# Cross attention and a gated feed-forward in one launch: row sums by two heads, maxima further ahead at the attention's end, the first output product moved into the attention

## The chip, the cores and the metric

The kernel runs on one core of a Trainium2 chip (trn2). A core has five engines that run their own instruction streams and wait for one another by semaphores: TensorE (PE; its weight loads are listed as PEld), VectorE (DVE), ScalarE (ACT), GpSimd (POOL) and SyncE (SP), which here only issues DMAs. The metric is the device time of one launch in microseconds (us), the median of several runs. Before the change it is 3091.47 us (3 runs, 3091.46 to 3092.13).

## The reference, cut to what matters

`x` and `ctx` are 8 x 1024 x 512 in fp32, all weights 512 x 512. There are 16 heads of 32.

```python
q, k, v = split(layernorm(x) @ Wq.T), split(ctx @ Wk.T), split(ctx @ Wv.T)
scores = einsum('bhqd,bhkd->bhqk', q, k) / sqrt(32)          # mask: all true
attn = softmax(scores)
x = x + merge(einsum('bhqk,bhkd->bhqd', attn, v)) @ Wo.T

y = layernorm(x)                                             # feed-forward over time
y_prev = y shifted by one row (a zero row first)
xr = mu_r * y + (1 - mu_r) * y_prev
xk = mu_k * y + (1 - mu_k) * y_prev
r = sigmoid(xr @ W_r.T)
out = x + r * (square(relu(xk @ W_k.T)) @ W_v.T)
```

## The kernel before

The program is three blocks, one after the other, each with its own code for the five engines and a meeting of all of them at its end: `project` (q, k and v), `attend`, and `finish` (output product, residual and feed-forward). Nothing is planned at run time: every engine does its instructions in the order in which the code writes them, and waits on counting semaphores.

**Precision.** Operands of the large products are split into a high and a low part, so a product of 128 x 512 is 12 matmuls (`products`, L79: four chunks of the depth, three pairs of parts). A group of 48 matmuls is a whole product of 512 x 512 by 512 rows.

**Attention.** The work is cut into 64 *halves* (NH): 8 batches x 4 groups of 4 heads x 2 halves of the 1024 queries. A half n has 32 *units* (U): unit u takes head u % 4 and the 128 keys of chunk u // 4. TensorE makes the score tile of a unit (128 keys x 512 queries, L715) into one of three score banks, ScalarE takes the exponential of it into `b_prob` (L827). The maxima that the exponentials need are found ahead of them: TensorE makes the same scores the other way round (L56, into four banks `b_m`), VectorE reduces each (L841), and once the 32 tiles of a half are done they are turned by a transpose (L758), split, and carried by two DMAs into the operand of the score matmuls (`max_set`). The list `fills` holds all these tiles and turns in order, `begin[n]` says where half n starts in it; `fills_at(n, u)` spreads them evenly over the units, 33 a half in the steady state, 19 in half 62 and none in half 63. The first unit of a half waits for the DMAs of its maxima.

Every eight units TensorE gathers the products with v (`gather`, L727, 32-column strips side by side, 16 matmuls in the trace for each two key chunks). The row sums of half n-1 are made in half n at unit 19 (`make_sums`, L739): GpSimd has by then added the `b_prob` of key chunks 0 to 5 head by head into `b_acc` (20 additions of 128x512, L800; `ADDED` = 6), and TensorE sums `b_acc` and chunks 6 and 7 over the keys with a block of ones: three parts, 8 matmuls in the trace each. ScalarE copies the sums out (L815), DMAs spread them (L646), VectorE inverts them (L860), a DMA stores them.

At the end of `attend` the output weights are turned in half 63 (`turn_wo`, L766), and VectorE divides and splits the first 512 rows' attention (L881 to L888), after the inverses of half 62 and before those of half 63.

**The last block** has 16 stages, one for 512 rows. A stage on TensorE is: k product (L79, `c_a`), the next stage's output product (`c_v`<-`q_first`,`pair`), r product, the turn of the next normalised rows (L1082), v product. Ahead of the first stage stand the output product of stage 0, mixed with the turns of the three feed-forward weights (L1060), which SyncE loads at the block's start; then residual, statistics, GpSimd's power (L1041), normalising (L1210), the turn of x, the mix of rows (L1222, L1227), ScalarE's splits (L1133). GpSimd divides the next stage's attention (`divide`, L1033), ScalarE makes the high part (`a_split`, L1122), GpSimd the low one (L1037).

## Time and profile before

| | |
|---|---|
| median of 3 runs | 3091.47 us |
| the profiled execution | 3090.01 us |
| its span, first to last instruction | 3088.2 us |
| PE busy | 3027.3 us (98%), 16048 matmuls |
| DVE busy | 2181.1 us (71%) |
| ACT busy | 1546.7 us (50%) |
| POOL busy | 1775.7 us (57%) |
| mean granted TensorE clock | 0.990 |
| costliest group of POOL (L800, 1024 additions) | 1275.3 us, 1290 ns each |

The span in 40 slices of 77 us (a digit is the busy share in tenths; PEclk is the granted TensorE clock in tenths):

```profile
PE   8999999999999999999999999999987999999999
...
POOL 0000001089999999999999999999971222222120
PEclk9999999989999999999999999999997999999999
```

The first eight slices are the projections, the next 22 the attention, the last ten the last block. Engines overlap, so busy times don't add up to the span; a matmul's length in the trace is that of its passage through the array, and the next one starts before it ends. Two matmuls of 512 columns start some 0.24 us apart.

### The profile page before, as it was taken

How to read it: one execution, taken by the hardware profiler on the slowest of the kernel's cores; microseconds unless marked ns; L12 is line 12 of the kernel's file. 1: busy time of each engine (PE TensorE's matmuls, PEld its weight loads, DVE VectorE, ACT ScalarE, POOL GpSimd, SP SyncE). 2: the span in 40 equal slices, each digit the busy share in tenths (PEclk: the TensorE clock that was granted, in tenths of full speed). 3: DMA queues.
4: the chain of work that ended last, by engine and by line, in shares of the span. 5: the costliest groups of instructions: out<-in, count | busy, mean ns of one | idle time of the engine just before them, and what ended most of it. 6: DMA issues, size and time to landing. Idle time of an engine off the chain costs nothing. (4 is left out here: it accounts for less than half of the span.)

```text
span 3088.2 us, 46782 instructions
## 1 busy us (share of the span) xinstructions
PE 3027.3 (98%) x16048; PEld 2001.0 (65%) x16048; DVE 2181.1 (71%) x3809; ACT 1546.7 (50%) x2886; POOL 1775.7 (57%) x1353
## 2 busy tenths in 40 slices
PE   8999999999999999999999999999987999999999
PEld 6888888755555555555555555555535888888887
DVE  5444445677777777777777777777746877877876
ACT  3222222156666666666666666666653433443442
POOL 0000001089999999999999999999971222222120
PEclk9999999989999999999999999999997999999999
DMA  6655555452323233232323232323213223223221
GB/s 223 215 190 211 196 197 204 160 149 71 98 71 94 74 87 81 76 92 73 92 70 94 68 95 71 98 71 98 61 40 109 69 94 109 78 85 109 89 74 55
DMA packets 209886, 331.15 MB, mean 107 GB/s; under 512 B 40058, under 2 KB 74898, under 8 KB 209714
## 3 DMA queue, kind: packets, MB, share of 16 engines
q1 hardware_dynamic: 209716, 329.01, 35.1%
q8 instruction: 91, 1.49, 0.2%
q14 instruction: 79, 0.65, 0.1%
HBM read 209.20 MB, written 118.10 MB: 106 GB/s over the span
## 5 line engine op out<-in xcount | busy, mean ns | idle before, releaser
L841 DVE TENSOR_REDUCE part_max<-b_m 128x1 f32<-128x512 f32 x2002 | 1231.7, 677 | 384.4 <-PE b_m L56 384.4
L800 POOL TENSOR_TENSOR b_acc<-b_acc,b_prob 128x512 f32<-128x512 f32 x1024 | 1275.3, 1290 | 0.0
L827 ACT ACTIVATE b_prob<-b_score 128x512 f32<-128x512 f32 x2048 | 1037.7, 625 | 260.8 <-PE b_score L715 144.4
L727 PE MATMUL b_out<-b_prob,b_v_in 128*32 128x512 f32 x4096 | 496.3, 602 | 1.0 <-ACT b_prob L827 1.0
L715 PE MATMUL b_score<-q_first,k_first 99*128 99x512 f32 x1024 | 422.8, 417 | 3.6 <-DMA q_first<-max_half 2.4
L715 PE MATMUL b_score<-b_q_stack,b_k_stack 99*128 99x512 f32 x1024 | 422.0, 418 | 4.4 <-DMA b_q_stack<-max_half 3.6
L56 PE MATMUL b_m<-b_k_stack,b_q_stack 97*128 97x512 f32 x1024 | 405.0, 401 | 0.0
L56 PE MATMUL b_m<-k_first,q_first 97*128 97x512 f32 x978 | 387.9, 402 | 0.0
L800 POOL TENSOR_TENSOR b_acc<-b_prob 128x512 f32<-128x512 f32 x256 | 320.7, 1288 | 90.5 <-ACT b_prob L827 90.5
L715 PEld LDWEIGHTS b_score<-b_q_stack,b_k_stack 99*128 99x128 f32 x1024 | 192.6, 189 | 184.5 <-issue 105.8
L715 PEld LDWEIGHTS b_score<-q_first,k_first 99*128 99x128 f32 x1024 | 194.2, 190 | 179.2 <-issue 106.6
L357 POOL TENSOR_TENSOR a_rstd<-a_variance,a_power 128x4 f32<-128x4 f32 x14 | 14.2, 1011 | 454.2 <-DVE a_variance L425 454.2
L727 PEld LDWEIGHTS b_out<-b_prob,b_v_in 128*32 128x32 f32 x4096 | 107.4, 109 | 240.9 <-issue 177.5
L56 PEld LDWEIGHTS b_m<-b_k_stack,b_q_stack 97*128 97x128 f32 x1024 | 194.9, 190 | 39.7 <-DVE part_max L841 15.2
L1037 POOL TENSOR_TENSOR pair<-whole,pair 128x2048 fp32r<-128x2048 f32 x15 | 73.3, 4888 | 241.5 <-ACT pair L1122 241.5
L56 PEld LDWEIGHTS b_m<-k_first,q_first 97*128 97x128 f32 x978 | 186.4, 191 | 37.6 <-DVE part_max L841 14.4
L79 PE MATMUL c_a<-c_xk,c_w 128*128 128x512 f32 x768 | 181.2, 396 | 12.7 <-ACT c_act_sq L1145 7.0
L79 PE MATMUL c_v<-q_first,pair 128*128 128x512 f32 x768 | 179.9, 393 | 6.8 <-DVEq L1171 6.8
L79 PE MATMUL a_p<-a_xT,a_w 128*128 128x512 f32 x768 | 184.5, 394 | 0.0
L79 PE MATMUL a_p<-a_w,a_cT 128*128 128x512 f32 x768 | 184.2, 393 | 0.0
L79 PE MATMUL a_p<-a_cT,a_w 128*128 128x512 f32 x768 | 179.3, 390 | 0.0
L79 PE MATMUL c_v<-c_w,c_kact 128*128 128x512 f32 x768 | 178.4, 391 | 0.0
(123 smaller groups left out, 3358.6 us busy)
## 6 DMA issues: line engine op xcount, KB each, us to landing
q_half<-a_q_out SPq DMA_DIRECT2D x32, 1024.0 KB, 6.1
k_half<-pair SPq DMA_DIRECT2D x32, 1024.0 KB, 5.4
q_first<-q_half SPq DMA_DIRECT2D x96, 256.0 KB, 4.6
k_first<-k_half SPq DMA_DIRECT2D x192, 128.0 KB
b_q_stack<-q_half SPq DMA_DIRECT2D x96, 256.0 KB, 4.5
b_k_stack<-k_half SPq DMA_DIRECT2D x192, 128.0 KB
a_x_in<-in_x_dram SPq DMA_DIRECT2D x16, 1024.0 KB, 7.5
a_c_in<-in_ctx_dram SPq DMA_DIRECT2D x16, 1024.0 KB, 5.5
```

What stands on the lines that cost most here:

```text
L56: return nc.tensor.matmul(bank[:], q_stack[0:STACK, t % 2, h, qt * P:(qt + 1) * P], k_stack[0:STACK, h, j * BLK:(j + 1) * BLK], start=True ...
L79: last = nc.tensor.matmul(out, stat(s, c), mov(m, c), start=n == 0, stop=n == 3 * C - 1)
L357: nc.gpsimd.tensor_tensor(rstd[:], variance[:], power[:], ALU.pow).then_inc(rstd_made, 1)
L715: nc.tensor.matmul(score[place(n, u) % RING][:], k_stack[p][0:STACK + 2, h, kc * P:(kc + 1) * P], q_stack[p][0:STACK + 2, n % 2, h, :], st ...
L727: last = nc.tensor.matmul(out_bank[h * DH:(h + 1) * DH, :], v_in[p][:, kc, h * DH:(h + 1) * DH], prob[kc][:, h, :], tile_position=(0, h * DH),
L800: nc.gpsimd.tensor_tensor(total[:, h, :], prob[0][:, h, :] if kc == 1 else total[:, h, :], prob[kc][:, h, :], ALU.add).then_inc(pool_added, 1)
L827: nc.scalar.activation(prob[kc][:, h, :], score[place(n, u) % RING][:], ACT.Exp).then_inc(read_out, 1)
L841: nc.vector.tensor_reduce(part_max[t % 2][:, col, j:j + 1], bank[:], mybir.AxisListType.X, ALU.max).then_inc(m_free, 1)
L1037: nc.gpsimd.tensor_tensor(a_half[1][:], a_in[:], a_half[0][:].bitcast(F32), ALU.subtract).then_inc(a_low, 1)
```

## The change

There are five edits.

- **Row sums.** GpSimd adds two heads in one instruction (`WIDE` = 2: 128x1024, 10 additions a half for chunks 1 to 5), and for halves 0 to 61 one more addition, over 128 of the 512 columns of chunk 6 for all four heads (`PARTLY`). TensorE's sums of chunk 6 start at column 128 in those halves. ScalarE's overwriting of `b_prob` waits for the matching counts. In half 62 GpSimd adds chunks up to 4, in half 63 up to 3; TensorE sums the others, and the last sums stand partly ahead of the last gather.
- **The ramp.** `begin[n]` moves by 1 to 10 tiles for halves 53 to 62 (`RAMP`), so halves 52 to 61 fill 34 entries, and half 62 only 9: one in each of units 0 to 7, the last turn at unit 13. The output weights are turned at units 16, 20, 24 and 28 of half 62. The four banks of the maxima are now one set of four, `v_bank`, that all three blocks share.
- **The first output product** and the residual of stage 0 are done at the end of `attend`; x's first 512 rows are loaded near its start (`x_first`).
- **Loads.** W_r is loaded in half 63, W_v at the start of the last block, ahead of the inverses and the attention of stage 1. There is one buffer `b_raw` in place of two.
- **The start of the last block** is written out apart from the loop: GpSimd divides stage 1's attention ahead of its first power; the weights' turns are spread over the turn of x, the k product's operands and the k product itself; in the first stage ScalarE's relus alternate with its splits for r.

```diff
@@ maxima_order
-    begin = [min(turned[n] + 1 + AHEAD - LAG, len(fills)) for n in range(NH)] + [len(fills)]
+    begin = [min(turned[n] + 1 + AHEAD - LAG + max(0, n + 2 + RAMP - NH), len(fills)) for n in range(NH)] + [len(fills)]
@@ attend
+        def added(n):
+            return ADDED if n < NH - 2 else ADDED - 1 - (n + 2 - NH)
+
+        def adds_before(n):
+            return min(n, NH - 2) * A + sum(STEPS * (added(t) - 1) for t in range(NH - 2, n))
+
         def fills_at(n, u):
             span = begin[n + 1] - begin[n]
+            if n == NH - 2:
+                if u == LAST_TURN:
+                    return range(len(fills) - 1, len(fills))
+                return range(begin[n] + u, begin[n] + u + 1) if u < span - 1 else range(0)
...
-                parts = [acc[n % 2]] + prob[ADDED:]
-                for k, part in enumerate(parts):
+                parts = [acc[n % 2]] + prob[added(n):]
+                if first == 0:
+                    pe.wait_ge(pool_added, adds_before(n + 1))
+                    pe.wait_ge(read_out, sums_place(n) - (RING - 1))
+                for k, part in list(enumerate(parts))[first:stop]:
+                    at = PARTLY if k == 1 and n < NH - 2 else 0
                     for h in range(HG):
-                        last = nc.tensor.matmul(bank[h * DH:(h + 1) * DH, :], ones_block[:], part[:, h, :],
+                        last = nc.tensor.matmul(bank[h * DH:(h + 1) * DH, at:BLK], ones_block[:], part[:, h, at:BLK],
...
+            singles = KC - added(NH - 1)
+            make_sums(NH - 1, 0, singles)
             gather(NH - 1, BLOCKS - 1)
-            make_sums(NH - 1)
+            make_sums(NH - 1, singles)
+            pe.wait_ge(wo_low, C)
+            pe.wait_ge(a_low, G)
+            for tt in range(TT):
+                products(nc, v_bank[tt][:], lambda s, c: a_half[s][:, c, tt * P:(tt + 1) * P],
+                         lambda s, c: wo[s][:, c, :]).then_inc(o_done, 1)
@@ attend, gpsimd
-                        nc.gpsimd.tensor_tensor(total[:, h, :], prob[0][:, h, :] if kc == 1 else total[:, h, :],
-                                                prob[kc][:, h, :], ALU.add).then_inc(pool_added, 1)
+                            pool.wait_ge(pool_added, adds_before(n) + (STEPS * (kc - 2) + step + 1))
+                        nc.gpsimd.tensor_tensor(total[:, heads, :], prob[0][:, heads, :] if kc == 1 else total[:, heads, :],
+                                                prob[kc][:, heads, :], ALU.add).then_inc(pool_added, 1)
+                if n < NH - 2:
+                    pool.wait_ge(read_out, place(n, ADDED * HG + HG - 1) + 1)
+                    pool.wait_ge(pool_added, n * A + A - 1)
+                    nc.gpsimd.tensor_tensor(total[:, :, 0:PARTLY], total[:, :, 0:PARTLY], prob[ADDED][:, :, 0:PARTLY],
+                                            ALU.add).then_inc(pool_added, 1)
@@ attend, vector, after the last inverse
+            dve.wait_ge(x_loaded, 16)
+            for tt in range(TT):
+                dve.wait_ge(o_done, tt + 1)
+                nc.vector.tensor_tensor(x_first[:, tt, :], v_bank[tt][:], x_first[:, tt, :], ALU.add).then_inc(x1_made, 1)
@@ finish, sync
-            sp.dma_start(w_in[1][:], weights[2].rearrange("(o p) c -> p o c", p=P)).then_inc(w_loaded[1], 16)
-            load_x(0, 0)
-            sp.dma_start(w_in[2][:], weights[3].rearrange("(o p) c -> p o c", p=P)).then_inc(w_loaded[2], 16)
+            sp.dma_start(w_in[2][:], weight_v.rearrange("(o p) c -> p o c", p=P)).then_inc(w_loaded, 16)
+            load_inverse(0, 1)
             load_a(0, 1)
+            sp.wait_ge(w_turned, 3 * C)
             load_x(0, 1)
-            sp.wait_ge(o_done, TT)
-            load_inverse(0, 1)
@@ finish, gpsimd
+            divide(1)
             raise_power(0)
             pool.wait_ge(mix_low, C)
-            divide(1)
@@ finish, scalar
+            def stage(n, ahead, begin=False):
+                if begin:
+                    for o in range(C):
+                        relu(n, o)
+                        if o == 1:
+                            weight_high(3 * C - 2)
+                            weight_high(3 * C - 1)
+                        mix_split(n, 1, range(o, o + 1))
+                    for o in range(C):
+                        square_high(n, o)
...
+            for m in range(C):
                 weight_high(m)
+            a_split(1)
             turned_copy(0)
-            mix_split(0, 0)
-            mix_split(0, 1)
-            with act.Fori(0, NB * B - 1) as n:
+            for c in range(C):
+                mix_split(0, 0, range(c, c + 1))
+                weight_high(C + c)
+            for m in range(2 * C, 2 * C + 2):
+                weight_high(m)
+            stage(0, True, begin=True)
+            with act.Fori(1, NB * B - 1) as n:
```

GpSimd at the end of the attention and the start of the last block, before (a row is one or more like instructions in the order of the program; `whole` and `pair` are the attention of a stage and its parts, `c_rstd` is the power):

```order
L800 TENSOR_TENSOR b_acc<-b_prob 128x512 x4
L800 TENSOR_TENSOR b_acc<-b_acc,b_prob 128x512 x16
L800 TENSOR_TENSOR b_acc<-b_prob 128x512 x4
L800 TENSOR_TENSOR b_acc<-b_acc,b_prob 128x512 x16
...
L1027 MEMSET c_power 128x4
L1041 TENSOR_TENSOR c_rstd<-c_variance,c_power 128x4
L1033 TENSOR_TENSOR whole<-whole,pair 128x2048
```

And now:

```order
L839 TENSOR_TENSOR b_acc<-b_prob 128x1024 x2
L839 TENSOR_TENSOR b_acc<-b_acc,b_prob 128x1024 x8
L844 TENSOR_TENSOR b_acc<-b_acc,b_prob 128x4x128
L839 TENSOR_TENSOR b_acc<-b_prob 128x1024 x2
L839 TENSOR_TENSOR b_acc<-b_acc,b_prob 128x1024 x6
L839 TENSOR_TENSOR b_acc<-b_prob 128x1024 x2
L839 TENSOR_TENSOR b_acc<-b_acc,b_prob 128x1024 x4
...
L1071 MEMSET c_power 128x4
L1077 TENSOR_TENSOR whole<-whole,pair 128x2048
L1085 TENSOR_TENSOR c_rstd<-c_variance,c_power 128x4
```

Twenty additions of 128x512 became ten of 128x1024 and one of 128x4x128, the last two halves have 8 and 6, and the division (`whole<-whole,pair`) stands ahead of the power.

TensorE in half 63 from its row sums of half 62 into the last block, before:

```order
L739 MATMUL b_score<-b_acc,b_ones_block 32x512 x4
L739 MATMUL b_score<-b_prob,b_ones_block 32x512 x8
L715 MATMUL b_score<-b_q_stack,b_k_stack 128x512 x8
L727 MATMUL b_out<-b_prob,b_v_in 32x512 x8
L715 MATMUL b_score<-b_q_stack,b_k_stack 128x512 x4
L727 MATMUL b_out<-b_prob,b_v_in 32x512 x8
L739 MATMUL b_score<-b_acc,b_ones_block 32x512 x4
L739 MATMUL b_score<-b_prob,b_ones_block 32x512 x8
...
L79 MATMUL c_v<-q_first,pair 128x512 x12
L1060 MATMUL c_a<-ident,o_nat 128x128 x8
```

And now, from the eight units behind those sums on (`v` is the shared set of banks, `b_out` the gather's bank):

```order
L742 MATMUL b_score<-b_q_stack,b_k_stack 128x512 x8
L754 MATMUL b_out<-b_prob,b_v_in 32x512 x8
L742 MATMUL b_score<-b_q_stack,b_k_stack 128x512 x4
L769 MATMUL b_score<-b_acc,b_ones_block 32x512 x4
L769 MATMUL b_score<-b_prob,b_ones_block 32x512 x12
L754 MATMUL b_out<-b_prob,b_v_in 32x512 x8
L769 MATMUL b_score<-b_prob,b_ones_block 32x512 x4
L80 MATMUL v<-q_first,pair 128x512 x48
...
L1102 MATMUL c_t<-ident,o_nat 128x128 x8
L1102 MATMUL c_a<-ident,o_nat 128x128 x8
L1117 MATMUL c_t<-ident,c_xn 128x128 x16
```

The last sums have four probability parts (x12 and x4) in place of two and stand around the gather, and 48 matmuls of the output product follow inside the attention; the last block begins with the turns of W_k and then of x.

## Rows read from the trace of the kernel before

**Rows 1.** Busy by engine: us, busy (instructions), clock, DMA share, GB/s
```profile
1400.00:1700.00 300.00, 300.00 (x1757) 159.27 (x1749) 231.89 (x414) 197.70 (x391) 286.54 (x231) 1.00 0.32 86
```

**Rows 2.** Timeline, TensorE, half 61: start, length, instruction, in one half
```profile
2230.53 0.40 PE L715 MATMUL b_score<-q_first,k_first 99*128 99x512 f32 x1
2230.77 0.40 PE L56 MATMUL b_m<-b_k_stack,b_q_stack 97*128 97x512 f32 x1
...
2234.23 1.04 PE L739 MATMUL b_score<-b_acc,b_ones_block 128*32 128x512 f32 x8
2235.09 1.90 PE L739 MATMUL b_score<-b_prob,b_ones_block 128*32 128x512 f32 x16
```

**Rows 3.** Timeline, GpSimd, halves 59 to 61
```profile
2171.87 5.01 POOL L800 TENSOR_TENSOR b_acc<-b_prob 128x512 f32<-128x512 f32 x4 [1.22 <-ACT b_prob L827]
...
2198.02 5.01 POOL L800 TENSOR_TENSOR b_acc<-b_prob 128x512 f32<-128x512 f32 x4 [1.24 <-ACT b_prob L827]
2202.98 19.91 POOL L800 TENSOR_TENSOR b_acc<-b_acc,b_prob 128x512 f32<-128x512 f32 x16
```

**Rows 4.** The page's groups: busy, mean ns, idle before
```profile
L1037 POOL TENSOR_TENSOR pair<-whole,pair 128x2048 fp32r<-128x2048 f32 x15 | 73.3, 4888 | 241.5 <-ACT pair L1122 241.5
```

**Rows 5.** Timeline, TensorE, from the end of half 62 into the last block
```profile
2269.18 0.47 PE L715 MATMUL b_score<-b_q_stack,b_k_stack 99*128 99x512 f32 x1
...
2274.30 2.36 PE L715 MATMUL b_score<-b_q_stack,b_k_stack 99*128 99x512 f32 x4 [3.59 <-DMA b_q_stack<-max_half]
...
2288.96 3.62 PE L727 MATMUL b_out<-b_prob,b_v_in 128*32 128x512 f32 x16
...
2298.75 1.92 PE L727 MATMUL b_out<-b_prob,b_v_in 128*32 128x512 f32 x16
...
2306.54 1.90 PE L739 MATMUL b_score<-b_prob,b_ones_block 128*32 128x512 f32 x16
2315.23 5.10 PE L79 MATMUL c_v<-q_first,pair 128*128 128x512 f32 x12 [6.79 <-DVEq L1171]
```

**Rows 6.** Busy by engine, 5 us in half 63, columns as in rows 1
```profile
2290.00:2295.00 5.00, 5.00 (x39) 1.10 (x28) 0.00 (x0) 0.00 (x0) 5.00 (x5) 0.76 0.00 0
```

**Rows 7.** Timeline, ScalarE, half 63
```profile
2295.72 4.02 ACT L827 ACTIVATE b_prob<-b_score 128x512 f32<-128x512 f32 x8
2301.21 2.07 ACT L827 ACTIVATE b_prob<-b_score 128x512 f32<-128x512 f32 x4 [1.47 <-PE b_score L715]
```

**Rows 8.** Timeline, VectorE, half 63
```profile
2299.56 7.20 DVE L881 TENSOR_TENSOR whole<-whole,pair 128x512 f32<-128x512 f32 x2
```

**Rows 9.** Timeline, the DMA queue of SyncE, last block
```profile
2314.95 0.40 SPq L1011 DMA_DIRECT2D c_act_sq<-in_L_ffn_W_r_dram  x1
...
2384.63 1.83 SPq L985 DMA_DIRECT2D pair<-inverse_rows  x4
```

**Rows 10.** DMA issues from 2270 to 2330 us: KB each, us to landing
```profile
c_act_sq<-in_L_ffn_W_r_dram SPq DMA_DIRECT2D x1, 1024.0 KB, 5.2
c_mixed<-in_L_ffn_W_v_dram SPq DMA_DIRECT2D x1, 1024.0 KB, 10.1
```

**Rows 11.** Timeline, GpSimd, last block
```profile
2338.43 1.02 POOL L1041 TENSOR_TENSOR c_rstd<-c_variance,c_power 128x4 f32<-128x4 f32 x1 [23.37 <-DVE c_variance L1207]
...
2391.60 4.60 POOL L1033 TENSOR_TENSOR whole<-whole,pair 128x2048 f32<-128x2048 f32 x1 [2.22 <-DMA pair<-inverse_rows]
```

**Rows 12.** Timeline, VectorE, last block
```profile
2339.49 1.91 DVE L1210 TENSOR_SCALAR c_xn<-c_x,c_moments,c_rstd 128x512 f32<-128x512 f32 x4 [1.21 <-POOL c_rstd L1041]
```

**Rows 13.** Timeline, TensorE, last block
```profile
2320.17 1.03 PE L1060 MATMUL c_a<-ident,o_nat 128*128 128x128 f32 x8
...
2351.03 7.07 PE L79 MATMUL c_a<-c_xk,c_w 128*128 128x512 f32 x24 [5.72 <-DVE c_xk L1232]
2365.07 8.49 PE L79 MATMUL c_a<-c_xk,c_w 128*128 128x512 f32 x24 [6.97 <-ACT c_act_sq L1145]
...
2408.47 11.04 PE L79 MATMUL c_a<-c_xk,c_w 128*128 128x512 f32 x48
```

More of the change, by code:

```diff
@@ L37 @@
 AHEAD = 14
+RAMP = 10
 def maxima_order():
@@ L123, in project @@
         mask_row = sb("mask_row", [B, L], F32R)
-        x_in = [sb(f"x_in{j}", [P, TT, D]) for j in range(NB)]
+        x_in = [x_first, sb("x_in1", [P, TT, D])]
         c_in = [sb(f"c_in{j}", [P, TT, D]) for j in range(NB)]
@@ L904, in sem @@
             return ctx.enter_context(nc.semaphore("c_" + name))
-        wo, a_in, a_half, _, _, mus, _ = first_stage
-        x1 = [sb(f"x1_{j}", [P, TT, D]) for j in range(NB)]
+        wo, a_in, a_half, _, _, mus, _, _, x_first = first_stage
+        x1 = [x_first, sb("x1_1", [P, TT, D])]
         xn = sb("xn", [P, TT, D])
@@ L969, in finish @@
         block = ctx.enter_context(nc.Block())
-        w_bank = a_bank + t_bank
-        def later_turns(tt):
-            return range(C * tt, C * tt + C) if tt < 3 else range(0)
+        w_bank = t_bank + a_bank + v_bank + t_bank + t_bank
         @block.sync
@@ L1083, in turn @@
                     last.then_inc(turned, 1)
-            def stage(n, ahead):
+            def stage(n, ahead, begin=False):
                 pe.wait_ge(mix_low, n * (2 * C) + C)
@@ L1090, in stage @@
                              lambda s, c: xk[s][:, c, :]).then_inc(k_done, 1)
+                    if begin and o == 1:
+                        for m in range(3 * C - 2, 3 * C):
+                            pe.wait_ge(w_low, m - 1)
+                            turn_weight(m)
                 if ahead:
@@ L1104, in stage @@
                              lambda s, c: wv[s][:, c, :]).then_inc(v_done, 1)
-            attention_out(0, 0)
-            pe.wait_ge(w_low, 3 * C)
+            pe.wait_ge(loaded[1], 16)
+            for m in range(C):
+                turn_weight(m)
+            pe.wait_ge(w_low, 2)
             turn(0)
-            with pe.Fori(0, NB * B - 1) as n:
+            for m in range(C, 2 * C):
+                turn_weight(m)
+            pe.wait_ge(t_free, 2 + C)
+            pe.wait_ge(w_loaded, 16)
+            for m in range(2 * C, 2 * C + 2):
+                turn_weight(m)
+            pe.wait_ge(w_low, C)
+            stage(0, True, begin=True)
+            with pe.Fori(1, NB * B - 1) as n:
                 stage(n, True)
@@ L1128, in turned_copy, with mix_split @@
                     nc.scalar.activation(xT[:, c, 1:1 + BLK], t_bank[c % 2][:], ACT.Copy).then_inc(t_free, 1)
-            def mix_split(n, k):
-                for c in range(C):
+            def mix_split(n, k, chunks=range(C)):
+                for c in chunks:
                     act.wait_ge(mix_made, n * (2 * C) + (k * C + c + 1))
@@ L1189, in residual @@
                 n = NB * i + j
-                dve.wait_ge(x_loaded[j], i * 16 + 16)
-                for tt in range(TT):
-                    dve.wait_ge(o_done, n * TT + (tt + 1))
-                    nc.vector.tensor_tensor(x1[j][:, tt, :], v_bank[tt][:], x1[j][:, tt, :], ALU.add).then_inc(v_free, 1)
-                    if isinstance(n, int) and n == 0:
-                        for m in later_turns(tt):
-                            weight_low(m)
+                begin = isinstance(n, int) and n == 0
+                if not begin:
+                    dve.wait_ge(x_loaded[j], i * 16 + 16)
+                    for tt in range(TT):
+                        dve.wait_ge(o_done, n * TT + (tt + 1))
+                        nc.vector.tensor_tensor(x1[j][:, tt, :], v_bank[tt][:], x1[j][:, tt, :], ALU.add).then_inc(v_free, 1)
                 for tt in range(TT):
@@ L1292, in _ @@
             mix(0, 0)
+            for m in range(C, 2 * C + 2):
+                weight_low(m)
             mix(0, 1)
+            for m in range(2 * C + 2, 3 * C):
+                weight_low(m)
             carry(0)
@@ L1322, in block_program @@
         whole = ctx.enter_context(nc.sbuf_tensor("whole", [P, C, BLK], F32))
+        x_first = ctx.enter_context(nc.sbuf_tensor("x_first", [P, TT, D], F32))
+        v_bank = [ctx.enter_context(nc.psum_tensor(f"v{k}", [P, BLK], F32)) for k in range(TT)]
         mus = [ctx.enter_context(nc.sbuf_tensor(f"mu{k}", [P, C], F32)) for k in range(2)]
@@ L1325, in block_program @@
         inverse_of = inverse_rows.ap().rearrange("(b g j) h t -> b j h g t", g=G, j=NB)
-        first_stage = ([q_first[:, s, :, :] for s in range(2)], whole, pair, attended_of, inverse_of, mus, (mu_r, mu_k))
+        first_stage = ([q_first[:, s, :, :] for s in range(2)], whole, pair, attended_of, inverse_of, mus, (mu_r, mu_k), x,
+                       x_first)
         with ExitStack() as scope:
```

139 lines of the change are left out of this document (80 added, 59 removed).

## The prediction, made before the changed kernel was run

> **What bounds the kernel now.** I read the busy shares by stage first, then the timelines of single engines. In the middle of the attention TensorE is busy all 300 of 300 us at clock 1.00, and GpSimd 286.5 of them [rows 1]; the reader should see that nothing else stands at the wall, and that GpSimd has little air. A half of the attention (32 score tiles of one group of heads) lasts 26.15 us: so far apart are two first additions of GpSimd, which idles only 1.22 to 1.24 us in between [rows 3]. Then the end: TensorE stands from 2269.65 to 2274.30, until the last maxima have come back by DMA; the last row sums end at 2308.44 and the last block's first product starts only at 2315.23 [rows 5]. In the last block, begun at 2314.95 [rows 9], the first k product comes at 2351.03 and the second stage's at 2408.47, though a stage holds only four groups of 48 matmuls of 11.04 us [rows 13]. So there are three places: 62 halves at TensorE's pace, the ramp at the attention's end, and the start of the last block.
>
> **The change part by part.** All terms are against the profiled execution: 3090.01 us, span 3088.2; the runs' median is 3091.47, 1.46 more, which I add at the end.
>
> 1. Row sums. One part of a row sum takes 0.86 us (2234.23 to 2235.09, [rows 2]): 8 matmuls on four column strips, two passes over 512 columns. GpSimd now adds 128 of the columns of one part, so that part streams 384: 0.86 x 128/512 = 0.215 us less per half, in 62 halves 13.3 us. TensorE has no idle time there, so I count all of it; the ends are 0 (should another engine take over) and -13.3. **-13.3**
>
> 2. GpSimd's bill for it. Before, 20 additions in 24.87 us (2198.02 to 2222.89, [rows 3]), 1.245 each. Now 10 additions over two heads, one of 512 elements, and a wait of that one on its predecessor. A two-head addition is not in the trace. Above it is bound by two single ones, 2.49; below by the line from 512 elements (1.25) to the 2048 of a 4.60 us addition [rows 11], 2.37, and 4.89 for another [rows 4] gives 2.46. I take 2.40, nearest the faster row, and 0.1 for the wait: 24.0 + 1.25 + 0.1 = 25.35 us, against a half of 25.93. It fits with 0.6 us to spare, at the upper end (26.25) it does not: rival A. **0**
>
> 3. Ten maxima tiles move from half 62 into halves 52 to 61, one each. A tile costs TensorE 0.24 us (2230.53 to 2230.77, [rows 2]): +2.4 there. In half 62 their absence gives back little, since ScalarE then sets the pace: I take 0.4, ends 0 and 2.4. VectorE has room (231.9 of 300 us busy, [rows 1]). **+2.0**
>
> 4. The stall before half 63. The last maxima now leave TensorE at unit 13 of half 62, with 18 units, over 9 us, still ahead; the way back (transpose, split, DMA) is the 4.65 us of the stall itself [rows 5], which go. What is late next is ScalarE's exponentials, already counted. **-4.65**
>
> 5. Half 63. Its row sums of half 62 take one part more on TensorE (0.86); the last ones take two more, but four parts now run while ScalarE ends its last units, and the order comes out even (+0.1). GpSimd's 6 additions (14.4 us) end well before they are asked for. **+0.95**
>
> 6. The clock. Without maxima tiles TensorE works at ScalarE's pace: 8 exponentials take 4.02 us and the next 8 start 5.49 us after the first [rows 7], and TensorE's part of those 8 units is some 2 us. In half 63 of before one such stretch was followed by 3.62 us for a group of 16 matmuls, the next by 1.92 [rows 5], and the granted clock of 2290 to 2295 was 0.76 [rows 6], a part of it at 1.2 GHz. The level costs 1.7 us where it hits such a group. Before had two hits (one from the stall that goes); over a unfilled stretch about twice as long I take two. **+0.6**, ends -2.8 and +8.
>
> The Trainium skill, TensorE: Matmul & The Clock Gate (Part 1: The HAM clock gate), puts it the hard way round: the half rate is the default and activity lifts it. By that rule taking tiles out of halves 62 and 63 invites the lower level for longer than two hits; taken to its end that is rival B.
>
> 7. The join of the two blocks. Before, 2308.44 to 2314.95 = 6.5 us went into copy, DMA, reciprocal, DMA. Now the 48 matmuls of the first output product (11.04, as any such group, [rows 13]) follow the last sums at once, over that chain, then one residual addition and the block's end (0.7 + 0.4): 12.2 us. This needs the divided attention ready in time. Before it was late, as VectorE's first two multiplications took 7.20 us [rows 8] beside GpSimd's additions; now GpSimd, with 6 additions of 2.4 us in this half, has ended by then. If the chain is late all the same, up to those 7.2 us come back. **+5.7**
>
> 8. Block start to first k product. Before 36.1 us. Removed: product, weight turns and residual ahead of the statistics. Added: GpSimd divides the second half stage's attention before it raises the power, so the norm waits for DMAs. Three MB stand in one queue: Wv 5.2 us (as Wr landed), inverses 7.0 alone (2384.63 to 2391.60, [rows 9, 11]), less the 2.75 that a DMA costs beside its 2.45 per MB (5.2 and 10.1 for the first and third MB, [rows 10]) = 4.2, attention 2.45: 11.9. Then division 4.6, power 1.0 [rows 11], normalising 1.9 [rows 12]: 19.4. From there to the k product 9.6 as before (2341.40 to 2351.03, [rows 12, 13]), and three weight copies of 0.6 between ScalarE's splits: 1.8. Sum 30.8; TensorE's six weight turns (about 1 us each, [rows 13]) lie beside it. Ends: 26 (DMAs in parallel) and 35 (turns at half clock in the way). **-5.3**
>
> 9. First k product to second. Before 57.4 us, with TensorE waiting 6.97 us on ScalarE in the middle and 8.49 for its next 24 matmuls instead of 5.5 [rows 13]. Now the division of the next attention is over, ScalarE's big split too, and its relus stand between the r splits. TensorE's work: 4 x 11.04 + 1.8 for x's turn + two weight turns 1.7 = 47.7. Ends 47.7 and 57.4; I take it all, because r's operand is needed only 22 us after k's first. **-9.7**
>
> The Trainium skill, SBUF — State Buffer (Who interferes with whom), says that a VectorE instruction with two SBUF inputs and a GpSimd one that reads SBUF exclude each other for a whole instruction. Rows 8 show it. It speaks against step 9, as GpSimd's subtraction now starts exactly with the first k product; by the rule VectorE's r mix starts some 4.6 us late, which those 22 us cover, so the sum stays.
>
> Sum: -13.3 + 2.0 - 4.65 + 0.95 + 0.6 + 5.7 - 5.3 - 9.7 = -23.7. 3090.0 - 23.7 = 3066.3, with 1.46: **3068 us**.
>
> **Rivals.** A, GpSimd becomes the bound. For it: 286.5 of 300 us busy now, and the upper price of step 2, 26.25 us against 25.93. Its lag would grow 0.32 us a half, 20 us in 62; TensorE asks for the sum 11 us after GpSimd ends it (2222.89 to 2234.23, [rows 2, 3]), so 9 to 11 are left: 3078. Against: half the instructions must save something.
> B, slower than before: TensorE's clock stays at 1.2 GHz from unit 8 of half 62 through the first output product. Units hide under ScalarE, but eight gathers cost 1.7 each (13), the sums of halves 61 to 63 10, the product 11: +34, so 3102. It decides from 14 hits of 1.7 us on, which eat the 23.7. Against: the group at full speed at 2298.75 [rows 5] after such a stretch.
> C, the last block gains little: relus behind r splits behind a blocked VectorE, so that TensorE waits in the first stage nearly as before: step 9 gives 3 instead of 9.7: 3075. For it: ScalarE now has 24 instructions in one strict row there.
> D, the DMAs land sooner or the turns hide wholly: step 8 gives 10: 3063.
>
> **How the numbers follow.** Forecast 0.65, A 0.09, B 0.03, C 0.15, D 0.08. The range takes in A, C and D with most of their width: 3060 to 3079. A measurement here tells 0.2%, 6.2 us, from none. Forecast, C and D are all beyond it, A nearly always; within it and above I leave 0.03 and 0.04, B and what I don't see.
>
> **What would show it.** Right: first additions of GpSimd 25.9 us apart with idle time of 0.3 to 0.8 before them; sums' middle part at 0.65; no wait for the maxima's DMA before half 63; the first output product right behind the last sums; the second stage's k product 47 to 49 us after the first. Wrong: GpSimd without idle time and TensorE or ScalarE waiting on b_acc (A); TensorE's clock under 0.7 over halves 62 and 63 (B); TensorE waiting on ScalarE between the first k products (C). If TensorE's half stays above 26.1 us though TensorE never waits, step 1 is wrong.

## The result: 3071.4 us, and the profile after

The changed kernel takes 3071.39 us (median of 4 runs, 3069.73 to 3071.88) beside 3091.47 before (4 runs, 3088.95 to 3092.13). The ratio is 0.9938, with a 95% interval of 0.9925 to 0.995. The profiled execution took 3070.95 us, its span is 3069.2. Forecast were 3068 and the range 3060 to 3079.

The page of the kernel after: busy times by engine, slices of 77 us, and the groups of GpSimd's additions and of half the score matmuls (busy, mean ns of one, idle time before them).

```profile
PE 3012.7 (98%) x16072; PEld 2001.7 (65%) x16072; DVE 2151.0 (70%) x3808; ACT 1508.9 (49%) x2857; POOL 1747.0 (57%) x769
...
PE   8999999989999999999999999999996999999999
...
POOL 0000001069999999999999999999962122122120
PEclk9999999989999999999999999999998999999999
...
L839 POOL TENSOR_TENSOR b_acc<-b_acc,b_prob 128x1024 f32<-128x1024 f32 x506 | 1189.2, 2391 | 0.0
...
L742 PE MATMUL b_score<-q_first,k_first 99*128 99x512 f32 x1024 | 422.3, 416 | 7.8 <-DMA q_first<-max_half 6.6
...
L839 POOL TENSOR_TENSOR b_acc<-b_prob 128x1024 f32<-128x1024 f32 x128 | 302.8, 2386 | 83.4 <-ACT b_prob L873 77.6
```

TensorE has lost 14.6 us of work and is still the engine at the wall. The row of L742 holds what the prediction had not priced: 6.6 us of waiting for one DMA.

I cut both spans at the same instructions. A half is counted from ScalarE's copy of the gather (`b_raw`) in one half to the same copy one half later; the first and the last pieces are cut at TensorE's matmuls.

| stretch | before | after | difference | forecast (step) |
|---|---|---|---|---|
| start to first score | 622.13 | 623.90 | +1.77 | 0 |
| first score to the gather copy in half 1 | 32.78 | 36.59 | +3.81 | 0 |
| 51 halves | 1332.73 | 1320.99 | -11.74 | |
| ten halves of the ramp | 261.05 | 263.19 | +2.14 | |
| half 62 | 30.96 | 24.59 | -6.37 | the last three: -15.95 (1, 3, 4) |
| rest of half 63, to the last sums | 28.79 | 29.55 | +0.76 | +1.55 (5, 6) |
| join of the blocks | 6.51 | 12.36 | +5.85 | +5.7 (7) |
| block start to first k product | 36.08 | 31.33 | -4.75 | -5.3 (8) |
| first to second k product | 57.44 | 46.91 | -10.53 | -9.7 (9) |
| the rest | 679.75 | 679.75 | 0.00 | 0 |

Sum -19.1. The three lines of the attention's body come to -15.97 and the last block's two to -15.28 in place of -15.0; what the forecast lacked stands in the first two lines. That the body's three lines meet their forecast of -15.95 is luck in part: by the prediction's own terms they should be -11.0, +0.25 and -5.3, so the first and the third gave 0.8 and 1.1 more and the second 1.9 less.

**The start.** The first line is not the change. TensorE's first twelve-matmul products, before:

```profile
21.65 3.01 PE L79 MATMUL a_p<-a_xT,a_w 128*128 128x512 f32 x12
...
25.29 2.98 PE L79 MATMUL a_p<-a_xT,a_w 128*128 128x512 f32 x12
```

And after:

```profile
22.28 3.96 PE L80 MATMUL a_p<-a_xT,a_w 128*128 128x512 f32 x12
...
26.88 3.00 PE L80 MATMUL a_p<-a_xT,a_w 128*128 128x512 f32 x12
```

In the kernel after, the first product still runs slowly for a part of its length, and the second starts 1.59 us later; 1.77 us is the delay at the first score, 600 us on. The twelve traces of this case (before, after and the ten experiments) fall into two groups: in seven the second product starts at 25.3 to 25.7 us and the first score at 622.1 to 622.8, in five at 26.6 to 27.5 and at 623.5 to 624.3. Kernels with the same code there stand in both groups, e1 in the first and the changed kernel in the second. So TensorE reached its full speed earlier in some executions than in others, and this line is chance.

**The steady state.** GpSimd and TensorE in the kernel after (start, length, instruction, in brackets the idle time before it and its releaser); they answer to [rows 3] and [rows 2].

```profile
1413.39 4.73 POOL L839 TENSOR_TENSOR b_acc<-b_prob 128x1024 f32<-128x1024 f32 x2 [0.97 <-ACT b_prob L873]
1418.08 18.82 POOL L839 TENSOR_TENSOR b_acc<-b_acc,b_prob 128x1024 f32<-128x1024 f32 x8
1437.04 1.28 POOL L844 TENSOR_TENSOR b_acc<-b_acc,b_prob 128x512 f32<-128x512 f32 x1
1439.30 4.74 POOL L839 TENSOR_TENSOR b_acc<-b_prob 128x1024 f32<-128x1024 f32 x2 [0.97 <-ACT b_prob L873]
...
1423.02 1.04 PE L769 MATMUL b_score<-b_acc,b_ones_block 128*32 128x512 f32 x8
1423.88 1.69 PE L769 MATMUL b_score<-b_prob,b_ones_block 128*32 128x384 f32 x16
```

A half is 1439.30 - 1413.39 = 25.91 us long, and GpSimd still idles 0.97 of it. Eight two-head additions take 18.82 us, 2.35 each. The 16 matmuls of the two probability parts take 1.69 us in place of 1.90 [rows 2].

**The early wait.** SyncE's DMA queue and the first score of half 1 on TensorE, after:

```profile
636.56 2.13 SPq L720 DMA_DIRECT2D x_first<-in_x_dram  x1
642.63 1.18 SPq L654 DMA_DIRECT2D q_first<-max_half  x2
...
654.12 0.79 PE L742 MATMUL b_score<-q_first,k_first 99*128 99x512 f32 x1 [6.64 <-DMA q_first<-max_half]
```

And before:

```profile
640.86 1.18 SPq L633 DMA_DIRECT2D q_first<-max_half  x2
...
648.14 0.79 PE L715 MATMUL b_score<-q_first,k_first 99*128 99x512 f32 x1 [2.43 <-DMA q_first<-max_half]
```

The 1 MB load of x is issued 6 us ahead of the two small DMAs that carry the maxima of half 1. They are on their way from 642.63 to 654.12, 11.5 us; before it was 7.3. TensorE waits 4.2 us longer, once. Over all traces, first score to gather copy takes 36.6 to 38.5 us in the six with the three early loads (x and two weights), 32.8 to 33.0 in the three with two, and 27.5 to 27.6 in the three with none.

**The attention's end and the last block.** TensorE, after, answering to [rows 5] and [rows 13]:

```profile
2270.40 2.45 PE L742 MATMUL b_score<-b_q_stack,b_k_stack 99*128 99x512 f32 x5 [0.31 <-ACT b_prob L873]
...
2287.25 3.59 PE L754 MATMUL b_out<-b_prob,b_v_in 128*32 128x512 f32 x16
...
2297.74 1.07 PE L769 MATMUL b_score<-b_prob,b_ones_block 128*32 128x512 f32 x8
2298.74 11.19 PE L80 MATMUL v<-q_first,pair 128*128 128x512 f32 x48
...
2342.50 5.69 PE L80 MATMUL c_a<-c_xk,c_w 128*128 128x512 f32 x24 [2.15 <-issue]
...
2348.82 5.70 PE L80 MATMUL c_a<-c_xk,c_w 128*128 128x512 f32 x24
2354.35 11.05 PE L80 MATMUL v<-q_first,pair 128*128 128x512 f32 x48
2365.24 11.09 PE L80 MATMUL c_a<-c_w,c_xr 128*128 128x512 f32 x48
```

No DMA wait is left before half 63, the output product follows the last sums at once, and from the first k product on the groups of 48 stand one behind the other. GpSimd, after, in the last block (answers to [rows 11]), and the DMA issues of 2270 to 2330 (answers to [rows 10]):

```profile
2325.47 4.49 POOL L1077 TENSOR_TENSOR whole<-whole,pair 128x2048 f32<-128x2048 f32 x1 [14.20 <-DMA whole<-attended]
2329.92 1.02 POOL L1085 TENSOR_TENSOR c_rstd<-c_variance,c_power 128x4 f32<-128x4 f32 x1
```

```profile
c_x<-in_L_ffn_W_v_dram SPq DMA_DIRECT2D x1, 1024.0 KB, 6.2
pair<-inverse_rows SPq DMA_DIRECT2D x4, 256.0 KB, 7.9
whole<-attended SPq DMA_DIRECT2D x1, 1024.0 KB, 11.4
```

### The profile page after: what moved, and what is told of

Its sections match the earlier page's. It is cut to its first block and busy times, and to the rows that moved or that the text cites. A ratio compares the mean times of both kernels' runs of the same rounds, so it can differ in the third digit from the quotient of the medians.

```text
span 3069.2 us, 45726 instructions
## 1 busy us (share of the span) xinstructions
PE 3012.7 (98%) x16072; PEld 2001.7 (65%) x16072; DVE 2151.0 (70%) x3808; ACT 1508.9 (49%) x2857; POOL 1747.0 (57%) x769
## 5 line engine op out<-in xcount | busy, mean ns | idle before, releaser
L887 DVE TENSOR_REDUCE part_max<-v 128x1 f32<-128x512 f32 x2002 | 1230.8, 678 | 358.5 <-PE v L57 358.5
L839 POOL TENSOR_TENSOR b_acc<-b_acc,b_prob 128x1024 f32<-128x1024 f32 x506 | 1189.2, 2391 | 0.0
L742 PE MATMUL b_score<-q_first,k_first 99*128 99x512 f32 x1024 | 422.3, 416 | 7.8 <-DMA q_first<-max_half 6.6
L742 PE MATMUL b_score<-b_q_stack,b_k_stack 99*128 99x512 f32 x1024 | 421.0, 417 | 1.4 <-ACT b_prob L873 1.3
L57 PE MATMUL v<-b_k_stack,b_q_stack 97*128 97x512 f32 x1024 | 405.5, 402 | 0.1
L57 PE MATMUL v<-k_first,q_first 97*128 97x512 f32 x978 | 387.8, 402 | 0.0
L839 POOL TENSOR_TENSOR b_acc<-b_prob 128x1024 f32<-128x1024 f32 x128 | 302.8, 2386 | 83.4 <-ACT b_prob L873 77.6
L742 PEld LDWEIGHTS b_score<-q_first,k_first 99*128 99x128 f32 x1024 | 194.2, 190 | 179.8 <-issue 106.5
L742 PEld LDWEIGHTS b_score<-b_q_stack,b_k_stack 99*128 99x128 f32 x1024 | 192.2, 188 | 181.0 <-issue 105.3
L57 PEld LDWEIGHTS v<-b_k_stack,b_q_stack 97*128 97x128 f32 x1024 | 194.8, 190 | 43.9 <-DVE part_max L887 18.8
L57 PEld LDWEIGHTS v<-k_first,q_first 97*128 97x128 f32 x978 | 186.3, 191 | 39.8 <-DVE part_max L887 16.0
L80 PE MATMUL v<-a_w,a_cT 128*128 128x512 f32 x768 | 184.4, 394 | 0.0
L80 PE MATMUL v<-c_w,c_kact 128*128 128x512 f32 x768 | 178.4, 391 | 0.0
L80 PE MATMUL c_a<-c_w,c_xr 128*128 128x512 f32 x768 | 177.4, 390 | 0.0
```

The source lines that it names most:

```text
L57: return nc.tensor.matmul(bank[:], q_stack[0:STACK, t % 2, h, qt * P:(qt + 1) * P], k_stack[0:STACK, h, j * BLK:(j + 1) * BLK], start=True ...
L80: last = nc.tensor.matmul(out, stat(s, c), mov(m, c), start=n == 0, stop=n == 3 * C - 1)
L742: nc.tensor.matmul(score[place(n, u) % RING][:], k_stack[p][0:STACK + 2, h, kc * P:(kc + 1) * P], q_stack[p][0:STACK + 2, n % 2, h, :], st ...
L839: nc.gpsimd.tensor_tensor(total[:, heads, :], prob[0][:, heads, :] if kc == 1 else total[:, heads, :], prob[kc][:, heads, :], ALU.add).the ...
L887: nc.vector.tensor_reduce(part_max[t % 2][:, col, j:j + 1], bank[:], mybir.AxisListType.X, ALU.max).then_inc(m_free, 1)
```

## The experiments

All are compared with the kernel before on the same chip (medians there: 3091.51 of 11 runs for e1 to e4, 3091.43 of 9 for e5 to e8, 3090.32 of 7 for e9 and e10). A difference between two versions from different chips is uncertain by about as much as these medians differ, 1.1 us; where it matters, lengths from the traces stand beside it. Unless said otherwise an edit is made to the changed kernel.

### The row sums: e7, e2, e3, e6

**e7**, the kernel before with the new row sums alone (`WIDE` = 2, `PARTLY` = 128, and the waits that belong to them).

> The kernel before with the new row sums alone (two heads at a time, 128 columns of chunk 6 on GpSimd in halves 0 to 61), without ramp, moved product or moved loads. Theory: 0.22 us less in each of 62 halves, 13.3 to 14 us in all, 3077.5 to 3078.5, and half 0 stays at about 32.8 us as no load was added. Rival: part of the changed kernel's 25.90 us a half comes from something else (its shared banks); then this kernel's halves are longer than 25.90 us.

Measured: 3078.24 us (3077.5 to 3079.2), ratio 0.9958 (0.9941 to 0.9974), -13.2.

**e2**, no columns for GpSimd:

```diff
-        A = STEPS * (ADDED - 1) + 1
+        A = STEPS * (ADDED - 1)
-        PARTLY = BLK // 4
+        PARTLY = 0
...
-                if n < NH - 2:
+                if PARTLY and n < NH - 2:
```

> GpSimd's one addition over 128 columns is left out and TensorE sums all 512 columns of chunk 6 again; two-head additions, ramp and the rest stay. Theory: TensorE's columns alone make the gain of the halves: each of 62 goes back from 25.90 to 26.12 us, +13.3 us, 3084.7. Rival: part of the 0.22 us a half comes from the two-head additions (fewer instructions and semaphores); then less than 10 us are lost. GpSimd's idle time per half should rise from 1.45 to about 2.9 us.

Measured: 3083.98 us (8 runs, 3081.41 to 3086.75), ratio 0.9976 (0.9965 to 0.9987), 12.6 us more than the changed kernel. The halves are 26.11 us long, as before the change, and GpSimd idles 2.3 to 2.6 us in each: the wider additions alone give TensorE nothing, they make the room.

**e3**, more columns:

```diff
-        PARTLY = BLK // 4
+        PARTLY = 224
```

> GpSimd adds 224 of the 512 columns of chunk 6 in place of 128, TensorE sums 288. Theory: TensorE saves 96 columns more, 0.16 us a half, 10.0 us in 62 halves: 3061.4. GpSimd's part grows by 4 x 96 elements at 2.3 ns, 0.88 us, inside its 1.45 us of idle time: half 25.74 us, GpSimd idle about 0.4. Rival: GpSimd cannot start earlier than the half's fifth exponential and its last addition waits on its predecessor, so it becomes the bound: halves of 25.9 us or more, no gain or a loss.

Measured: 3060.79 us (3059.84 to 3061.76), ratio 0.9901 (0.9885 to 0.9918). Halves of 25.74 us; 96 columns more took 0.16 us, as 0.86 x 96/512 says. GpSimd in the steady state of e3:

```profile
1430.94 2.12 POOL L844 TENSOR_TENSOR b_acc<-b_acc,b_prob 128x896 f32<-128x896 f32 x1
1433.08 4.75 POOL L839 TENSOR_TENSOR b_acc<-b_prob 128x1024 f32<-128x1024 f32 x2
1437.77 18.83 POOL L839 TENSOR_TENSOR b_acc<-b_acc,b_prob 128x1024 f32<-128x1024 f32 x8
1456.75 2.12 POOL L844 TENSOR_TENSOR b_acc<-b_acc,b_prob 128x896 f32<-128x896 f32 x1
```

The 0.97 of idle time is gone, and its cycle of 25.8 us is just TensorE's.

**e6**, the same additions one head at a time:

```diff
-        WIDE = 2
+        WIDE = 1
```

> GpSimd adds head by head again (20 additions of 512 elements, 1.245 us each) and keeps the addition over 128 columns. Theory: merging is what makes room for it (18.8 us for 8 two-head additions is 2.35 each, against 2.49 for two single ones). Without it GpSimd needs 24.9 + 1.25 + 0.15 for the waits = 26.3 us against TensorE's 25.9: its 0.4 us a half first use up its lead of some 11 us, then it is the bound: halves of 25.9 us at first, 26.3 later, 10 to 15 us slower than the changed kernel, 3081 to 3086. Rival: the lead lasts to the end (lag under 0.2 us a half) and the time stays within 2 us of 3071.4.

Measured: 3081.33 us (6 runs, 3079.36 to 3082.48), ratio 0.9967 (0.9954 to 0.9979). This is rival A, made true. GpSimd's busy time hides it (298.4 of the 300 us from 800 and 298.1 of those from 1700); the lengths of the halves show it: the first 26 last 25.90 us each, the later ones up to the ramp 26.29. GpSimd needs 26.30 from the start (1790.22 to 1816.52 below, and 26.29 at 817 us), and loses 0.39 a half to TensorE until its slack of some 10 us is spent. Then the row sums wait: weight loads and matmuls of TensorE, e6, 1700 to 2000 us, and GpSimd's rows there.

```profile
L769 PEld LDWEIGHTS b_score<-b_acc,b_ones_block 128*32 128x32 f32 x88 | 1.7, 108 | 12.3 <-POOL b_acc L844 12.3
...
L769 PE MATMUL b_score<-b_acc,b_ones_block 128*32 128x512 f32 x88 | 11.7, 605 | 2.3 <-POOL b_acc L844 2.2
...
1790.22 1.27 POOL L844 TENSOR_TENSOR b_acc<-b_acc,b_prob 128x512 f32<-128x512 f32 x1
1791.45 5.01 POOL L839 TENSOR_TENSOR b_acc<-b_prob 128x512 f32<-128x512 f32 x4
1796.42 19.96 POOL L839 TENSOR_TENSOR b_acc<-b_acc,b_prob 128x512 f32<-128x512 f32 x16
1816.52 1.27 POOL L844 TENSOR_TENSOR b_acc<-b_acc,b_prob 128x512 f32<-128x512 f32 x1
```

### The early load: e1

The load of `x_first` moved behind the DMAs of half 3:

```diff
-            sp.dma_start(x_first[:], x_of[0, 0:BLK, :].rearrange("(t p) c -> p t c", p=P)).then_inc(x_loaded, 16)
...
+                if n == 3:
+                    sp.dma_start(x_first[:], x_of[0, 0:BLK, :].rearrange("(t p) c -> p t c", p=P)).then_inc(x_loaded, 16)
```

> The load of x's first 512 rows (1 MB) moves from ahead of the first half's DMAs to behind those of half 3; nothing else changes. Theory: in the changed kernel that load stands ahead of the maxima's DMAs in the queue, so they land later and TensorE waits longer for half 1 (first exponential's wait 7.3 us in place of 3.1; half 0 took 36.6 us in place of 32.8). Then half 0 comes back to about 32.8 us and the time falls by about 3.8 us, to 3067.6. Rival: the longer half 0 has another cause (the weights' 2 MB, or chance of one execution), and the time stays at 3071.4 within 1 us. The projection's 1.8 us of delay should stay by the first theory if it lies in the shared banks, and vary from run to run if it is chance.

Measured: 3066.4 us (3063.51 to 3067.96), ratio 0.992 (0.9904 to 0.9937). TensorE, e1:

```profile
648.55 0.80 PE L743 MATMUL b_score<-q_first,k_first 99*128 99x512 f32 x1 [2.36 <-DMA q_first<-max_half]
```

The wait is back at 2.36, first score to gather copy at 32.97. So the position of the load in SyncE's queue is the cause, and it is the changed kernel's own loss of 3.6 to 3.8 us. The rest of the 5.0 between the medians is within their spread; the profiled executions are 7.4 apart, as e1's has 1.4 us less at the start and one slow gather of 1.7 less in half 63.

### The ramp: e5

```diff
-RAMP = 10
+RAMP = -2
-        LAST_TURN = 13
-        WO_BEHIND = (16, 20, 24, 28)
+        LAST_TURN = 23
+        WO_BEHIND = (24, 26, 28, 30)
```

> The changed kernel without the ramp: 33 entries in each half to 61, 19 in half 62, one a unit from unit 0 to 17, the last turn at unit 23, the output weights' turns at units 24, 26, 28 and 30. Theory: the ramp is not what removes the stall ahead of half 63, the place of the last turn is; and a tile more in a half costs more than its 0.24 us on TensorE (halves 52 to 61 took 26.3 us in place of 25.9, 0.4 each), as VectorE's reductions run behind in the fuller stretches. Then halves 52 to 61 take 259.0 us in place of 263.2, half 62 about 25.0 in place of 24.6, and the time falls by 3 to 4 us, to 3068. Rival: the ten tiles cost as much in half 62 as before it, or the maxima come too late for half 63: half 62 at 27 us or more and no gain.

Measured: 3068.18 us (3066.19 to 3068.74), ratio 0.9922 (0.9905 to 0.9939), 3.2 less than with the ramp. The ten halves take 259.09 us in place of 263.19, half 62 takes 25.50 in place of 24.59, and no wait for the maxima's DMA comes back: the last turn at unit 23 leaves eight units, and these are enough. The ramp thus costs 4.1 and returns 0.9. Of the 4.1, 2.4 are the ten tiles. TensorE's weight loads show a further sign, the ones for maxima tiles between 1985 and 2240 us, after (idle time last):

```profile
L57 PEld LDWEIGHTS v<-b_k_stack,b_q_stack 97*128 97x128 f32 x183 | 34.7, 189 | 10.5 <-DVE part_max L887 5.5 <-DVE max_half L894 0.2
...
L57 PEld LDWEIGHTS v<-k_first,q_first 97*128 97x128 f32 x134 | 25.4, 190 | 7.5 <-DVE part_max L887 3.9 <-DVE max_half L894 0.2
```

They wait 9.4 us for VectorE's reductions to free a bank, against 4.7 in the same stretch before. That the missing 1.7 us come from there is likely, but was not tested apart.

### The start of the last block: e4

GpSimd raises the power first and divides stage 1's attention behind it; ScalarE's split of that attention stands after the weights' last part:

```diff
-            divide(1)
             raise_power(0)
             pool.wait_ge(mix_low, C)
+            divide(1)
...
                             weight_high(3 * C - 1)
+                            a_split(1)
...
-            a_split(1)
             turned_copy(0)
```

> In the last block GpSimd raises the power of stage 0 first and divides stage 1's attention only behind the first operand of k; ScalarE's big split of it moves behind the third group of weights. Theory: the norm waited for 3 MB of DMAs and a division of 4.5 us that it does not need (power 18.8 us after the block's start, variance at 4.4). Then the first k product comes 18 to 20 us after the block's start in place of 31.3, and the time falls by 11 to 13 us, to 3059. Rival: the weights' turns, the DMA of W_v or the later division take the place of the wait: the k product comes at 25 us or later, or the first stage grows from 46.9 us by as much, and the time falls by less than 6 us.

Measured: 3061.07 us (3059.64 to 3063.99), ratio 0.99 (0.9883 to 0.9916), -10.3 against the changed kernel, a little less than the 11 to 13 expected. Block start to first k product fell from 31.33 to 17.30, so the whole price of the division's place was 14 us. In the changed kernel the variance is ready 4.6 us after the block's start and the power starts at 18.8: 9.7 us of this are the rest of the DMA wait shown above, 4.5 the division itself. In e4 GpSimd raises the power 0.15 us behind the variance. 2.9 came back in the next stretch. TensorE, GpSimd and VectorE, e4:

```profile
2347.09 11.20 PE L80 MATMUL v<-q_first,pair 128*128 128x512 f32 x48 [2.52 <-POOL pair L1081]
...
2332.50 4.64 POOL L1077 TENSOR_TENSOR whole<-whole,pair 128x2048 f32<-128x2048 f32 x1 [11.53 <-DVE c_xk L1308]
2342.48 4.55 POOL L1081 TENSOR_TENSOR pair<-whole,pair 128x2048 fp32r<-128x2048 f32 x1 [5.35 <-ACT pair L1173]
...
2342.95 4.63 DVE L1308 TENSOR_TENSOR c_xr<-c_mixed,c_xr 128x512 fp32r<-128x512 f32 x1 [1.75 <-ACT c_xr L1184]
```

The output product now waits 2.52 us for the attention's low part. VectorE's subtraction, 0.68 us alone, lasts 4.63 while GpSimd's, begun 0.5 us earlier, runs, and ends just behind it (2347.58 and 2347.03): the exclusion of two-input instructions that the Trainium skill tells of (SBUF — State Buffer, Who interferes with whom) is what this row shows, here beside a product that waits anyway.

### Together: e8, e9, e10

**e8** is e3 and e4 with all three early loads (x, and the two weights that stood ahead of it in the queue, W_o and W_k) behind half 3, and `a_split(1)` right after the first relu:

```diff
-            load_weights(sp, weights[:2], nat, loaded)
...
+                if n == 3:
+                    load_weights(sp, weights[:2], nat, loaded)
...
                         relu(n, o)
+                        if o == 0:
+                            a_split(1)
```

> The changed kernel with x's first rows and both early weights loaded behind half 3, 224 columns on GpSimd, the power ahead of the division, and ScalarE's big split right behind its first relu. Theory: the parts add up, as they lie in different places: loads -4 to -6 us, columns -10, power -12.5 (the first stage without its 2.5 us wait of the output product on GpSimd's subtraction): 3071.4 - 28 = 3043, between 3041 and 3046. Rival: with the halves at 25.74 us GpSimd's idle time is gone and the end of the attention waits for its last additions, or the earlier split makes a relu late: above 3047.

Measured: 3039.57 us (3039.24 to 3040.11), ratio 0.9832 (0.9815 to 0.9848), 1.4 below the range expected. Against the changed kernel by stretch: first score to gather copy -9.0 (27.58), 61 halves -8.0, to the k product -14.0, k to k +1.5, start -1.4. The first of these is where the surprise lies. With x alone moved it was 32.97; the two weights, which delayed the maxima in the kernel before too, cost another 5.4, though TensorE waited only 2.36 us for them. Busy by engine, columns as in [rows 1], of e1 and of e8 in and around the start of half 1:

```profile
648.00:656.00 8.00, 7.45 (x27) 3.69 (x28) 2.77 (x4) 2.94 (x6) 4.96 (x3) 0.58 0.27 62
```

```profile
640.00:656.00 16.00, 16.00 (x92) 8.62 (x91) 13.97 (x25) 11.31 (x23) 15.86 (x7) 1.00 0.28 74
```

With the wait, the granted clock of these 8 us is 0.58, so most of them pass at 1.2 GHz, the lower level; at full speed the same cycles would take 8 x 0.58 = 4.6 us. Of the 3.4 us between, 0.3 fall into the wait's last 0.55 us, which are within these 8, and cost nothing; that leaves 3.1 beside the wait's 2.4, in sum 5.5 against 5.4 measured. In e8 there is neither. Half 3 pays 1.5 for the three loads (27.27 in place of 25.75), 1.30 of it a wait of TensorE for a DMA, at clock 1.00.

The +1.5 between the k products has a cause of its own. VectorE's four normalisings for the next stage and GpSimd's division, e8:

```profile
2338.72 6.26 DVE L1285 TENSOR_SCALAR c_xn<-c_x,c_moments,c_rstd 128x512 f32<-128x512 f32 x4 [1.12 <-POOL c_rstd L1086]
...
2340.11 4.58 POOL L1078 TENSOR_TENSOR whole<-whole,pair 128x2048 f32<-128x2048 f32 x1 [1.43 <-DMA pair<-inverse_rows]
```

And in e9, below, with the same code there:

```profile
2335.21 1.92 DVE L1285 TENSOR_SCALAR c_xn<-c_x,c_moments,c_rstd 128x512 f32<-128x512 f32 x4 [1.12 <-POOL c_rstd L1086]
```

In e8 the division starts 1.39 us behind the first normalising, the fourth one ends only after it, and TensorE's turn of these rows comes 1.5 us late. In e9 it starts 1.44 us behind, and there the division is the longer one (4.92 us) and TensorE loses nothing. A few hundredths of a microsecond decide it; e10 went as e8.

**e9** is e8 without the ramp, the edit of e5.

> The combined version without the ramp: halves 52 to 61 get 33 entries as all others, the last turn of the maxima comes at unit 23 of half 62 and the output weights are turned behind it. If the ramp is only a cost here, the saving is that of the same edit made alone on the changed kernel (3071.4 to 3068.2, 3.2 us): 3036.4 us, range 3035 to 3038. If the version with power first needs the early maxima (half 63 must not wait), it shows a wait of up to 4.65 us before half 63 and 3039 to 3041.

Measured: 3036.33 us (3035.06 to 3038.19), ratio 0.9828 (0.9811 to 0.9844). The runs of e8 and e9 don't overlap. Ten halves 257.61 against 261.69, half 62 25.35 against 24.44: -3.2 in sum, which is the ramp's part. The medians differ by 3.2 too, but between them also stand the two chips (1.1 us in the kernel before) and the 1.5 us above, so the lengths are what shows it. It is the fastest of all versions, 35 us below the changed kernel.

**e10** is e8 with `PARTLY` = 256.

> The combined version with 256 in place of 224 columns of key chunk 6 added by GpSimd. If GpSimd's half is a plain sum (2.35 for each of ten additions, 2.12 x 1024/896 = 2.4 for the last one and 0.15 for its wait: 26.05 us) against TensorE's 25.69, its lag grows 0.36 us a half; the 9 to 11 us of slack last some 28 halves, and the other 34 run at 26.05: half lengths of 25.69 first and 26.05 later, in sum +9.6 -1.5 = +8 us, 3047 (range 3043 to 3050). The rival, that GpSimd simply keeps up (waits between engines give room): 3038.

Measured: 3041.67 us (3040.56 to 3044.23), ratio 0.9846 (0.9829 to 0.9862), below the range expected. The mechanism came as expected, its size not: 28 halves of 25.69, then 25.98, GpSimd's own pace. Up to the ramp that is +3.4 us against e8, not +8. I had let 34 halves be 0.3 longer, but those of the ramp were at 26.1 already, so only 23 count, at 0.24 each. So near 224 columns the two engines are even, and both neighbours (128, 256) are slower.

## Why the prediction was right, and where its sum was not

The time lies 3.4 us above the forecast and within the range. Between the profiled executions the sum is 4.6 us off (-19.1 for -23.7); the 1.46 us that the prediction added for the median were 0.44 after. No rival came. Step by step:

1. **Row sums, -13.3.** Right. e7 gives -13.2, e2 12.6 us for the columns, and a half is 0.21 (e2) to 0.23 us (before) shorter, forecast 0.215.
2. **GpSimd's bill, 0.** Right. A two-head addition takes 2.35, just below the lower bound of 2.37; GpSimd idles 0.97 where 0.6 was forecast. Had the upper price held, e6 shows the outcome: 26.3 us a half and +9.9, the mechanism and nearly the time of rival A.
3. **Ten tiles, +2.0.** Mis-sized: +3.2 by e5. In the ten halves they cost 4.1 in place of 2.4, in half 62 they returned 0.9 in place of 0.4.
4. **The stall, -4.65.** Right, a little small: from e7 to e5 half 62 fell by 5.3 (30.83 to 25.50), and no row has the wait. The gather behind the stall was slow as well (2.98 us at 2276.59 before, in place of 1.92), which the step left out. But it was the earlier last turn that did it, not the ramp.
5. **Half 63, +0.95.** Right: without a slow gather the stretch takes 27.9 us after (four traces), and 28.8 less the one hit's 1.7, 27.1, before: +0.8.
6. **The clock, +0.6.** Not worked out soundly, and measured 0: two hits against two would be 0, two against the one that stays +1.7, and +0.6 is neither. Both profiled executions have one hit in this stretch, others of these kernels none or three, so the 0 is chance too. By the rule that the prediction cites from the Trainium skill (TensorE: Matmul & The Clock Gate, Part 1: The HAM clock gate) rival B was open. The trace does not bear it out: the granted clock of 2287 to 2291 was 0.57 and of the next 7 us 1.00, so it stayed at single hits.
7. **The join, +5.7.** Right, +5.85.
8. **Block start to k product, -5.3.** Measured -4.75, but by two errors that cancel: the attention landed 14.3 us after the block's start, not 11.9, and what follows the power took 11.6, not 13.3. The step asked whether this order gains on the old one, not what the wait in it was worth: 14 us of these 31 were to be had (e4), less the 2.9 that came back.
9. **k to k, -9.7.** Right, -10.5: four groups and the turns with 0.3 us of waits. The 4.6 us that the prediction let VectorE's r mix start late by the Trainium skill's rule (SBUF — State Buffer, Who interferes with whom) were some 1.1: while GpSimd's subtraction ran (2342.62 to 2347.24), VectorE mostly had the weights' low parts to make, and only its next two instructions were held (2.02 us at 2345.90; the same two took 0.98 in e9's next stage).

**What the sum lacks** is a term for the load of x: moved to the attention's start, it is in none of the nine steps. It cost 3.6 (e1) to 3.8 us (against before), as a longer wait for the small DMAs behind it. The profile had the clue: TensorE already waited 2.43 us there in the kernel before. The other 1.8 us, ahead of the first score, is the chance shown under "The start": 1.8 of the 4.6 us by which the sum is off.

## What to carry to other kernels

A load put early "where there is room" has a place in a queue: look at what small DMA stands behind it and who waits for that one, and put bulk loads behind it. Where two engines share a running sum, split it so finely that both cycles are equal, and judge by the length of each period over the whole run, since slack hides the bound for dozens of periods. Of each instruction put ahead of another on one engine, ask not only whether it pays, but what it waits for.

## What the runs showed of the hardware

- A GpSimd addition of 128x1024 over two heads takes 2.35 us, two of 128x512 take 2.50 (19.96 for 16), and one of 128x896 2.12: each instruction less saves 0.15 us.
- Two small DMAs behind three loads of 1 MB in one queue came 11.5 us after their issue, behind two 7.3 us; with all three moved away TensorE does not wait for them at all (e8).
- A wait of 2.4 us cost more than itself (e1): the granted clock of 648 to 656 us, from its last 0.55 us on, was 0.58, some 3.1 us lost; one of 1.30 us in half 3 of e8 was followed by 1.00.
- At the start TensorE's first full-speed product came earlier or later by chance, and the first score, 600 us on, with it: 622.1 to 622.8 us in seven traces, 623.5 to 624.3 in five.
- Four VectorE normalisings of 128x512 took 6.26 us where GpSimd's division of 128x2048 got ahead of the fourth, and 1.92 where it did not, and then the division took 4.92 in place of 4.6 (e8, e9).
- In half 63 TensorE's clock fell for single gathers in some traces and not in others, with the same instructions ahead: from the gather copy in half 63 to the last sums it took 27.9 us in four traces, 29.5 to 29.6 in five and 32.8 in one. Where it falls, 16 matmuls take 3.59 us (clock 0.57 in 2287 to 2291) and else 1.92. Why a run has none, one or three of them stays open, so a difference of 1.7 us between two single traces of this kernel says nothing about an edit by itself.
